# A pass over sorted edge rows: 128-edge chunks, three buffers, rows written back whole, masks made in the pass

## The diff under test

`moved_pass` is written out in 14 chunks, of 64, twelve times 128, and 64 edges, over three buffers. VectorE writes its key comparison into the slice of `keep_s` that belongs to the chunk, and no longer copies the edge's number, which ACT takes in place of the key. A whole row of 68 words goes back to where it came from in `moved_rows`; `sums_s` is not written here. The three column stores stand ahead of the last chunk's store. What `masks_alone` computed from `skey` is computed at the end of the pass from `keep_s` and from each partition's first and last key, which TensorE shifts by one partition with two matmuls. `skey` and the phase `masks_alone` are gone. `carry` and `node_phase` read rows of 68 words from `moved_rows`, which gets one more row (zeros, for nodes without edges). The first key of a partition stays in a small tile `first_key`, which a later phase used to load.

A load now refills the buffer of the chunk three back, a store moves one unbroken run per partition, and the column stores have moved ahead of the last store. The core of the diff:

```diff
+    MOVED = (64,) + (P,) * 12 + (64,)
     @phase
     def moved_pass(last):
...
+        NB, NM = 3, len(MOVED)
+        at = [sum(MOVED[:n]) for n in range(NM)]
...
-            rows = [alloc(c, f"rows{b}", [P, T, RW]) for b in range(2)]
+            rows = [alloc(c, f"rows{b}", [P, max(MOVED), RW]) for b in range(NB)]
...
+                def load(n):
+                    b = n % NB
+                    if n >= NB:
+                        sp.wait_ge(taken, 3 * (n - NB + 1))
+                        sp.wait_ge(stored[b], n // NB * 16)
+                    sp.dma_start(rows[b][:, 0:MOVED[n], :], part(moved_rows[0:EP, :], n)).then_inc(rows_in[b], 16)
+
+                def store(n):
+                    sp.wait_ge(carried, n + 2)
+                    sp.dma_start(part(moved_rows[0:EP, :], n), rows[n % NB][:, 0:MOVED[n], :]).then_inc(stored[n % NB], 16)
+                for n in range(NB):
+                    load(n)
+                for n in range(NM - 1):
+                    store(n)
+                    if n + NB < NM:
+                        load(n + NB)
+                sp.wait_ge(taken, 3 * NM)
...
+                store(NM - 1)
...
+                    if n == NM - 1:
+                        dve.wait_ge(keyed, NM + 1)
+                        link(dve.tensor_copy(ends[:, 0:1], first_key[:, :]))
+                        link(dve.tensor_copy(ends[:, 1:2], key0[:, :]))
+                        link(dve.tensor_scalar(ends[:, :], ends[:, :], 1.0, None, ALU.add))
+                        dve.sem_inc(ends_in, 1)
...
+                dve.wait_ge(ends_out, 1)
+                link(dve.tensor_tensor(same_ends[:, :], ends[:, :], near[:, :], ALU.is_equal))
+                link(dve.tensor_copy(fk["s"][:, :], same_ends[:, 0:1]))
+                link(dve.tensor_reduce(out=m[:, 0:1], in_=kp[:, 1:NT], op=ALU.min, axis=AX.X))
...
+                link(dve.scalar_tensor_tensor(till[:, 0:NT - 1], kp[:, 1:NT], NOROW, col[:, 0:NT - 1], ALU.mult, ALU.add))
...
+                link(dve.tensor_reduce(out=m[:, 1:2], in_=till[:, :], op=ALU.min, axis=AX.X))
...
-        masks_alone("s", skey)
-        carry("conv0s", "s", sums_s, last, None)
+        carry("conv0s", "s", moved_rows, last, None)
...
-        node_phase("conv0n", hidden, fetch=("s", sums_s, F), weights=[(bd["a2"], A2)],
+        node_phase("conv0n", hidden, fetch=("s", moved_rows, RW), weights=[(bd["a2"], A2)],
```

More of the change, by code:

```diff
@@ L83, in gnn_resnorm @@
     rec = dram("rec", [EP, 3], I32)
-    moved_rows = dram("moved_rows", [EP, RW])
+    moved_rows = dram("moved_rows", [ROWS, RW])
     base_in = dram("base", [EP])
-    skey = dram("skey", [EP + 2], I32)
     sdst = dram("sdst", [EP], I32)
@@ new lines, in moved_pass @@
+        rows_in = [sem(f"moved_rows{b}") for b in range(NB)]
+        stored = [sem(f"moved_sums{b}") for b in range(NB)]
+        taken, made, keeps_made, keyed, scanned, carried, col_out = (
+            sem(f"moved_{n}") for n in ("taken", "consts", "keeps", "last_key", "scanned", "carried", "columns"))
+        ends_in, ends_out, all_in, all_out = (sem(f"moved_{n}") for n in ("end_keys", "end_keys_out", "kept", "kept_T"))
+        with ExitStack() as c, nc.Block() as block:
+            rows = [alloc(c, f"rows{b}", [P, max(MOVED), RW]) for b in range(NB)]
+            key0 = alloc(c, "key0", [P, 1], I32)
+            held = {n: alloc(c, f"col_{n}", [P, NT], I32) for n in ("edge", "dst", "base")}
+            col, till = alloc(c, "col", [P, NT], I32), alloc(c, "till", [P, NT])
+            rowb, rowf, m = alloc(c, "rowb", [P, 1], I32), alloc(c, "rowf", [P, 1]), alloc(c, "m", [P, 2])
+            shifts, ends, same_ends = alloc(c, "shifts", [P, 2, P]), alloc(c, "ends", [P, 2]), alloc(c, "same_ends", [P, 2])
+            ab = alloc(c, "ab", [P, F + 1])
+            near, pt = ps(c, "near", [P, 2]), ps(c, "kept_T", [F + 1, P])
+            kp = keep["s"]
+            part = lambda a, n: a.rearrange("(p t) f -> p t f", p=P)[:, at[n]:at[n] + MOVED[n], :]
@@ L1231, in _ @@
             @block.sync
             def _(sp):
[L1233 to L1241, removed]
@@ L1260, in _ @@
                 sp.dma_start(flat_(sedge), held["edge"][:, :]).then_inc(col_out, 16)
-                for b in range(2):
-                    sp.wait_ge(stored[b], NCH // 2 * 16)
-                sp.wait_ge(col_out, 96)
+                store(NM - 1)
+                for b in range(NB):
+                    sp.wait_ge(stored[b], (NM - b + NB - 1) // NB * 16)
+                sp.wait_ge(col_out, 48)
+            @block.gpsimd
+            def _(pool):
+                pool.iota(col[:, :], pattern=[[1, NT]], base=0, channel_multiplier=0).then_inc(made, 1)
+                pool.iota(rowb[:, :], pattern=[[0, 1]], base=0, channel_multiplier=NT).then_inc(made, 1)
+                pool.memset(shifts[:, :, :], 0.0).then_inc(made, 1)
+                pool.wait_ge(made, 3)
+                for n, base in enumerate((1, -1)):
+                    pool.affine_select(out=shifts[:, n, :], in_=shifts[:, n, :], compare_op=ALU.not_equal, fill=1.0,
+                                       base=base, pattern=[[-1, P]], channel_multiplier=1).then_inc(made, 1)
@@ L1265, in _ @@
+            @block.tensor
+            def _(pe):
+                pe.wait_ge(made, 5)
+                pe.wait_ge(ends_in, 1)
+                pe.matmul(near[:, 0:1], shifts[:, 0, :], ends[:, 1:2], start=True, stop=True)
+                pe.matmul(near[:, 1:2], shifts[:, 1, :], ends[:, 0:1], start=True, stop=True).then_inc(ends_out, 1)
+                pe.wait_ge(all_in, 1)
+                pe.transpose(pt[:, :], ab[:, :], ident[:, :]).then_inc(all_out, 1)
             @block.scalar
             def _(act):
[L1267 to L1270, removed]
+                for n in range(NM):
+                    act.wait_ge(rows_in[n % NB], (n // NB + 1) * 16)
+                    for k, name in enumerate(("edge", "dst", "base")):
+                        d, s_ = held[name][:, at[n]:at[n] + MOVED[n]], rows[n % NB][:, 0:MOVED[n], (F, F + 2, F + 3)[k]]
@@ L1300, in _ @@
-                pairs(dve, scan)
+                    dve.wait_ge(scanned, (n + 1) * F)
+                    dve.tensor_copy(last[:, 0:F], rows[b][:, w - 1, 0:F]).then_inc(carried, 1)
+                dve.wait_ge(ends_out, 1)
+                link(dve.tensor_tensor(same_ends[:, :], ends[:, :], near[:, :], ALU.is_equal))
+                link(dve.tensor_copy(fk["s"][:, :], same_ends[:, 0:1]))
+                link(dve.tensor_reduce(out=m[:, 0:1], in_=kp[:, 1:NT], op=ALU.min, axis=AX.X))
+                link(dve.tensor_tensor(m[:, 0:1], m[:, 0:1], same_ends[:, 0:1], ALU.mult))
@@ L1614, in _ @@
                 else:
-                    link(dve.scalar_tensor_tensor(row[:, :], cin[:, :], fk[o][:, 0:1], row[:, :], ALU.mult, ALU.add))
+                    link(dve.scalar_tensor_tensor(row[:, 0:F], cin[:, :], fk[o][:, 0:1], row[:, 0:F], ALU.mult, ALU.add))
                 dve.sem_inc(fx, 1)
```

109 lines of the change are left out of this document (46 added, 63 removed).

## The computation

```
def _hypergraph_conv(x, node_idx, edge_idx, D_inv, B_inv, W, b):
    xt = x @ W
    e = B_inv[:, None] * jax.ops.segment_sum(xt[node_idx], edge_idx, num_segments=NUM_HYPEREDGES)
    out = D_inv[:, None] * jax.ops.segment_sum(e[edge_idx], node_idx, num_segments=NUM_NODES)
    return out + b
...
h = jax.nn.relu(_hypergraph_conv(x, node_idx, edge_idx, D_inv, B_inv, W1, b1))
y = _hypergraph_conv(h, node_idx, edge_idx, D_inv, B_inv, W2, b2)
```

## Where the time went without the edit

| | us |
|---|---|
| median of three runs | 17267.54 (17266.72 to 17267.86) |
| the profiled execution | 17287.82, its span 17286.1 |
| DVE busy | 11671.8 (68% of the span) |
| POOL busy | 12216.5 (71%) |
| scans of `moved_pass` (line 1296) | 409.1 in 1664 instructions |

### Profiler output for the unedited kernel

The page is one execution under the profiler, slowest core; times in us unless marked ns, Lnnn a source line. Parts: engine busy times, 40 slices in busy tenths (PEclk is TensorE's granted clock), DMA queues, the critical chain, the costliest instruction groups (busy, mean ns, idle before and its releaser), DMA issues. The chain is left out here.

```text
span 17286.1 us, 115917 instructions
## 1 busy us (share of the span) xinstructions
PE 4026.1 (23%) x22754; PEld 3079.1 (18%) x22754; DVE 11671.8 (68%) x33588; ACT 2959.7 (17%) x3914; POOL 12216.5 (71%) x12294
## 2 busy tenths in 40 slices
PE   2333357676201111123333222222100001000000
PEld 2222256666100000011111212211100000000000
DVE  6777787777663433444444699998555555799998
ACT  1111112222001111123333122222000000111111
POOL 5777747777417777677776777776777776777774
PEclk6555578888655555555555555555555555555555
DMA  2222222222462222222222233333222222344442
GB/s 91 57 63 57 63 75 78 78 78 83 124 181 54 57 63 57 61 57 69 65 70 61 86 119 117 117 116 104 61 77 79 75 75 70 124 142 139 139 142 99
DMA packets 761406, 1522.92 MB, mean 88 GB/s; under 512 B 477594, under 2 KB 478127, under 8 KB 709476
## 3 DMA queue, kind: packets, MB, share of 16 engines
q1 hardware_dynamic: 366688, 1032.87, 16.6%
q0 software_dynamic: 392880, 471.96, 12.4%
q10 hardware_dynamic: 1348, 12.78, 0.2%
HBM read 718.52 MB, written 804.22 MB: 88 GB/s over the span
## 5 line engine op out<-in xcount | busy, mean ns | idle before, releaser
L883 POOL DMA_INDIRECT rows<-tab,idx x8320 | 8340.5, 1002 | 2687.5 <-issue 2544.4
L1190 DVE TENSOR_TENSOR_SCAN rows<-held,last,rows 128x64 f32<-128x64 f32 (+1 forms) x4992 | 1214.9, 326 | 1582.1 <-DMA rows<-tab,idx 1311.2
L530 POOL DMA_INDIRECT moved_rows<-recs,sidx x1664 | 1672.9, 1005 | 606.0 <-issue 506.8
L883 POOL DMA_INDIRECT rows<-sums,idx x1664 | 1573.1, 945 | 511.8 <-issue 506.9
L1012 DVE TENSOR_REDUCE held<-SQ 128x16 f32<-128x1024 f32 x208 | 254.8, 1225 | 1237.1 <-ACT SQ L983 876.5
L952 PE MATMUL dist_ps<-dist_w,a3T 65*128 65x512 f32 x416 | 392.7, 1099 | 2588.9 <-ACT a3T L976 2503.4
L1485 DVE TENSOR_TENSOR_SCAN H<-logits,H,neg_d 128x52 f32<-128x52 f32 x4096 | 904.5, 301 | 50.1 <-ACT logits L1434 32.5
L1515 DVE TENSOR_TENSOR_SCAN DN<-XB,last,VB 128x52 f32<-128x52 f32 x4096 | 910.7, 300 | 0.0
L1515 DVE TENSOR_TENSOR_SCAN DN<-XB,last,PB 128x52 f32<-128x52 f32 x4096 | 908.0, 302 | 2.3
L1939 DVE TENSOR_TENSOR tmp<-own,rows 128x4096 f32<-128x4096 f32 x26 | 115.1, 4426 | 935.3 <-DMA rows<-tab,idx 935.3
L1442 ACT ACTIVATE PB<-XB 128x3328 f32<-128x3328 f32 x64 | 190.5, 2977 | 3188.2 <-DVE XB L1492 3188.2
(11 more groups left out here) (398 smaller groups left out, 16473.2 us busy)
## 6 DMA issues: line engine op xcount, KB each, us to landing
sums<-DN SPq DMA_DIRECT2D x64, 3328.0 KB, 11.2
rows<-tab,idx POOLq DMA_INDIRECT x8320
sums<-rows SPq DMA_DIRECT2D x52, 2048.0 KB
sums_s<-rows SPq DMA_DIRECT2D x52, 2048.0 KB
maxes<-H SPq DMA_DIRECT2D x64, 1664.0 KB
rows<-moved_rows SPq DMA_DIRECT2D x26, 2176.0 KB
spread<-zeros SPq DMA_DIRECT2D x52, 1040.0 KB
own<-spread SPq DMA_DIRECT2D x26, 2080.0 KB
```

The source lines that it names most:

```text
L530: pool.indirect_dma_start(moved_rows if fill else rec, bass.IndirectOffsetOnAxis(ap=idx[b][:, j:j + 1], axis=0), recs[b][:, j, :], None).t ...
L883: pool.indirect_dma_start(rows[b][:, j, :], None, table, bass.IndirectOffsetOnAxis(ap=idx[b][:, j:j + 1], axis=0)).then_inc(rows_in[b], 16)
L1190: dve.tensor_tensor_scan(rows[b][:, :, f], k, rows[b][:, :, f], last[:, f:f + 1], ALU.mult, ALU.add).then_inc(scanned, 1)
```

## Expected

VectorE's scans bound the stage until 5031.85 us, then a tail of 42.55 us. Savings of 86.3 (scans), 11.4 (gaps), 31.0 (waits) and 32.5 (tail), less 0.5, make 160.7: 17267.5 to 17107 us, range 17090 to 17165.

## Measured

New time over old: 0.9913, so faster.

The changed kernel takes 17101.25 us in the median of four runs (17093.80 to 17173.24), the kernel before 17267.13 beside it (17265.72 to 17267.86): a ratio of 0.9913, 95% interval 0.9887 to 0.994. Measured again beside other kernels it took 17097.27 (17093.73 to 17105.10) against 17265.04, 0.9904 (0.9887 to 0.992). Later totals are compared with this 17097.3. The prediction was 17107 us, with a range of 17090 to 17165.

What follows compares the result with a forecast made beforehand.

Steps and rivals of the forecast that it cites:

- Scans: In the pass, 1664 scans of 64 edges become 128 of 64 and 768 of 128: 322.7 us, 86.3 less.
- first rival: Scans in the pass cost by the edge: 424 to 491.6 ns each, total 17142 to 17193 us; chance 6%.
- Gaps: Between the pass's chunks: 13 gaps of 0.65 us, 9.65 us with head and linked instructions, 11.4 less.
- Waits for loads: VectorE's waits for rows in the pass's loop: all 31.0 us gone, with unbroken store rows and three buffers.
- fourth rival's first case: The pass's first load shares engines evenly with longer loads behind it: 11.2 us more, 17118; no separate chance given.
- Tail: From the end of the pass's scans to the carry: 10 us instead of 42.55, 32.5 less; bounds 9.5 to 15.5.
- Later phases: Behind the pass: `conv0n` gathers of 272-byte rows cost nothing more, division on strided rows 0.5 us more.
- third rival: The unrolled pass's code is fetched behind transfers: 8 packets at 25 us, 200 us lost, 17307; chance 2%.

## Review

### Why the prediction was right

*Scans.* Predicted 24.27 us a block and 322.7 in all, 379 ns from one to the next; measured 24.15 and 321.3, 377.3 ns. The slope taken from 128 and 1664 edges was the right one of the two. The first rival (424 to 491.6 ns) fell.

*Gaps.* Predicted 0.65 us, measured 0.70; the comparison of 127 keys takes 0.38 us. The scans apart, 10.4 us of VectorE's 331.6 (4575.42 to 4907.04) are gaps and head, for 9.65 predicted.

*Waits for loads.* All but the first are gone, as predicted. Store and load take some 12.7 us each where 13.4 were worked out, and the DMA engines are 0.80 to 0.82 busy, less than the 0.9 foretold, so the margin was wider than the 1 to 2.5 us a chunk: 332 GB/s at 0.80 would be 415 when full (an estimate), where the prediction took 376 to 398. The fourth rival's first case did not come: with three loads issued at once the first landed after 7.6 us (4567.79 to 4575.42), as with two before (7.8). The reason was put too broadly, though: the step gave the 31 us to unbroken rows and third buffer together, and either would have done for 64 edges, while only the rows do at 128.

*Tail.* Predicted 10 us, measured 9.14. VectorE's chain ended it, at 4915.16; the last store had landed at about 4913.8 (issued by 4907.63, SP's wait for it 6.2 us). The prediction had the two the other way round: it took the last store for the later, 9.1 us behind the last scan, and it landed 6.8 behind it, VectorE's chain ending 8.1 behind it where 8.6 were predicted. That the sum came out near is in part luck. Of the 33.4 us that the tail lost (42.55 to 9.14; 32.5 predicted) the phase of its own accounts for 22.8 and the order of the columns for 4.8; the other 5.8 were not taken apart.

*Later phases.* 98 gathers at 947 ns (946 predicted), over 126.1 us as before (126.6).

*Sum.* Predicted 160.7 us less, 161.2 of them in the stage; measured 163.0 in the stage and 166 to 168 in the medians. In the stage the scans gave 87.7 (86.3 predicted), the gaps 10.6 (11.4), the waits 31.0 (31.0) and the tail 33.4 (32.5). The rest is within what single executions of unaltered stages differ: the first carry, ahead of the change, starts between 2248.6 and 2255.0 us in these profiles.

*Code.* The third rival priced 8 packets of code for the unrolled pass, at up to 25 us each. The pass fetched 9 (q14 in 4567 to 4907, 2 before), and no wait of VectorE for nothing is to be seen in it. So the straight code was free in this pass, as the Trainium skill has it (Runtime: NRT & Kernel Launch, Instruction fetch mechanics). What the prediction overlooked is that unrolling also shifts all code behind it. That the change itself escaped is chance: with it a wait of that kind arose in a stage between the two softmax stages (VectorE's line 1961, absent before). GpSimd's gathers set the time there, VectorE's wait for them fell from 935.3 to 902.0 us, and it cost nothing (2509.1 us with it in the second measurement, 2509.3 in the run with 64-edge chunks, which hasn't got it).

```profile
DVE own L1961 <- issue: 36.6, 11, 4.4
```

### What to carry to other kernels

Where a running scan has a fixed cost of 0.11 us, lengthen it until the transfers just stay ahead, and look first at whether both directions move unbroken runs: with chunks of 128 and three buffers that decided here between transfers that held VectorE up (284 GB/s at 0.98) and transfers that didn't (332 at 0.80). The phase that stored a column only to load it back cost 22.8 us here; its result could be made from what was still on the chip. After an edit that changes how much code is written out, compare the idle time called "issue" at the heads of the later loops, and the packets of the instruction queue in it, before believing a small difference: here four instructions made 39 us, and 276 idle ones took 39 us away.

### What the runs showed of the hardware

- The scan, in rows of 64: 245.8 ns from one to the next for 64 edges, 377.3 for 128, 510.8 for 192 (32.69 / 64): 2.05 and 2.09 ns an edge, and by the line through the first two some 114 ns that don't depend on the length.
- VectorE idles 3.2 us (45.3 / 14) at each jump back of its loop of two chunks in most runs, with one packet of instructions fetched, and 6.2 (86.2 / 14) with two in the last stage of two runs; straight code behind the loop's head stops up to 3.7 us as well, with one packet, after a number of instructions that is the same each time. The Trainium skill's account (Runtime: NRT & Kernel Launch, Instruction fetch mechanics), by which a taken branch may stall and code in sequence is fetched ahead, agrees with the first and not with the second.
- In the run with chunks of 192 the core moved 363 GB/s over 280 us (4570 to 4850; 353 to 359 in windows that begin 10 to 20 us later) with the DMA engines 0.86 busy, reads and writes of one table mixed, and loads alone 398 over 7 us. The 358 GB/s that the Trainium skill gives for the DRAM side (DMA: Bandwidth & Descriptors, Where 436 GB/s comes from) did not bind this core, running alone; the prediction's weighing of that rule held.
